# A two-layer decoder on one core: the last, quantised feed-forward stage written anew

## The diff under test

The quantised stage and the last slots of the attention stage ahead of it are edited; nothing else is.

Into the attention stage go guests: a step may be followed by a guest in a given slot. TensorE turns the weights and X there, ScalarE copies the weights, and VectorE takes the maximum of each tile of X once per slot, as its last step.

```diff
+class Turned:   # on_pe, with QX_BANK, QW_BANK = (1, 2, 0, 5), (0, 5, 6); end = SLOTS - 1
+    return {(end - 2, "project_outputs"): weights_0_1, (end - 1, "project_outputs"): chunk_0, (end, "outputs"): lambda: chunk(1),
+            (end, "turn_outputs"): weights_2, (end, "project_outputs"): chunks_2_3}
+    # on_act: copies of the turned weights
+    return {(SLOTS - 3, "rstd"): copy_0_1, (SLOTS - 1, "copy_turned"): lambda: copy_weights(2)}
 # cross_attention, on_dve
+        def largest(t, par):
+            wait(dve, s["x_new"], t + 1)
+            absmax(nc.vector, m.q_parts[:, t:t + 1], m.X[:, t, :]).then_inc(m.x_max, 1)
+                if last:
+                    run(largest, 4)
```

```diff
-    nc.tensor.transpose(psM[0:1, 0:P], m.q_col[:, 0:1], m.ident) ... matmul(psM[:, P:P + 1], m.ones_row[0:1, :], m.q_one[0:1, 0:1])
+    nc.tensor.matmul(psM[:, 0:P], m.q_col[:, 0:1].broadcast_to([P, P]), m.ident, start=True, stop=True)
+    link(v.tensor_reduce(m.q_t[:, 0:1], psM[:, 0:P], AX.X, ALU.max))
```

```diff
+def integers(buf, kind=I16):
+    return buf.bitcast(kind)[..., ::2]
+    nc.scalar.activation(m.S[:, c, :, :], integers(m.G[:, c, :, :]), ACT.Sigmoid, scale=m.q_s[:, 1:2])
-    link(v.tensor_scalar(S, S, SIG, MAGIC, ALU.mult, ALU.add)); v.tensor_scalar(S, S, MAGIC + SIG - 1, MAGIC, ALU.min, ALU.subtract)
+    v.tensor_scalar(m.S[:, c, :, :], m.S[:, c, :, :], SIG_MAX, SIG_MAGIC, ALU.min, ALU.add)
-    nc.gpsimd.tensor_tensor(...)   # 3 + 2 chunks
+    v.tensor_tensor(m.G[:, c, :, :], integers(m.S[:, c, :, :], U16), integers(m.G[:, c, :, :]), ALU.mult)      # product(c)
+    v.tensor_tensor(m.G[:, c, :, :], integers(m.G[:, c, :, :]), integers(m.U[:, c, :, :]), ALU.mult)           # product2(c)
```

```diff
+    absmax(v, m.q_parts[:, n:n + 1], m.G[:, n // NJ, n % NJ, :] if n < NP else piece(n))
+    for n in range(NP):
+        act.wait_ge(s["p_psum"], 2 * NP + n + 1)
+        shift(m.U[:, n // NJ, n % NJ, :], piece(2 * NP + n), m.q_k[:, 2:3]).then_inc(s["u_shifted"], 1)
```

The order on VectorE, from the first products to the last scale:

```diff
+    (12 gate maxima); column; up_max(0, 1); scale(1); up_max(1, 5)
+    sigmoid_integers(0); product(0); up_max(5, 8); sigmoid_integers(1); product_max(0); product(1); up_max(8, 12)
+    column; sigmoid_integers(2); scale(2); product(2); product_max(1); sigmoid_integers(3); product(3)
+    product_max(2); product_max(3); column; scale(3)
+    wait u_shifted; product2(0) in three pieces, its maximum; product2(1), maximum; (2); (3); column; scale(4)
```

More of the change, by code:

```diff
@@ L80, in __call__ @@
             step(self.at - phase, (self.cur + phase) % 2)
+        guest = self.after.get((self.at, step.__name__))
+        if guest:
+            guest()
 class Names:
@@ L433, in cross_attention @@
     vals = natural_values(nc, m, w, s, psV)
+    last = guests is not None
     def on_pool(pool):
@@ L592, in rstd @@
             tail.rstd(act, t, par)
+        after = guests.on_act(act) if last else {}
         def slot(at, cur):
-            run = Turn(at, cur)
+            run = Turn(at, cur, after)
             if biased:
@@ L1446, in _, with product @@
-            turn_max(0)
-            spread_max(0)
[L1448 to L1455, removed]
+            def product(n):
+                which, c, j = n // NP, n % NP // NJ, n % NJ
+                if n < NP and j == 0:
+                    pe.wait_ge(s["x_ready"], c + 1)
+                if n == 0:
+                    pe.wait_ge(m.qw_ready, 3)
+                if n < len(RING):
+                    if RING[n] in QX_BANK:
+                        pe.wait_ge(s["x_shifted"], QX_BANK.index(RING[n]) + 1)
+                elif n - len(RING) < NP:
+                    pe.wait_ge(s["g_copied"], n - len(RING) + 1)
+                elif n - len(RING) < 2 * NP:
+                    pe.wait_ge(s["piece_max"], n - len(RING) + 1)
+                else:
+                    pe.wait_ge(s["u_shifted"], n - len(RING) - 2 * NP + 1)
+                nc.tensor.matmul(piece(n), (w.gate, w.up, w.up)[which][:, j, :], m.xq[:, c, :], start=True,
+                                 stop=True).then_inc(s["p_psum"], 1)
@@ L1485, in apply, with gate_and_sigmoid @@
[L1485 to L1490, removed]
+            def gate_and_sigmoid(c):
+                shift(m.G[:, c, :, :], m.G[:, c, :, :], m.q_k[:, 1:2]).then_inc(s["g_shifted"], 1)
+                act.wait_ge(s["g_shifted"], c + 1)
+                nc.scalar.activation(m.S[:, c, :, :], integers(m.G[:, c, :, :]), ACT.Sigmoid,
+                                     scale=m.q_s[:, 1:2]).then_inc(s["sig_ready"], 1)
@@ L1528, in _ @@
-            apply(NC - 1)
+            for g, (t0, nt) in enumerate(GROUPS):
+                if g > 0 and ON_DVE[g - 1] < GROUPS[g - 1][1]:
+                    apply(g - 1)
+                act.wait_ge(s["var_ready"], g + 1)
+                nc.scalar.activation(m.lnvar16[:, t0:t0 + nt], m.meanvar16[:, t0:t0 + nt, 1], ACT.Ln, bias=m.eps[:, 0:1]).then_inc(s["ln_done"], 1)
+                act.wait_ge(s["ln_done"], g + 1)
+                nc.scalar.activation(m.rstd16[:, t0:t0 + nt], m.lnvar16[:, t0:t0 + nt], ACT.Exp, scale=-0.5).then_inc(s["rstd_ready"], 1)
@@ L1533, in _, with column, scale @@
             link = Chain(dve, s["step"]).link
[L1535 removed]
+            def column(parts):
                 v.tensor_reduce(m.q_col[:, 0:1], parts, AX.X, ALU.max).then_inc(s["col_ready"], 1)
[L1538 to L1543 removed]
+            def scale(k, unit=None):
@@ L1574, in _ @@
+            dve.wait_ge(m.x_max, NT)
+            column(m.q_parts[:, 0:NT])
+            scale(0)
             for c in range(NC):
@@ new lines, in _ @@
+            column(m.q_parts[:, 0:NP])
+            up_max(0, 1)
+            scale(1, x_unit)
+            link(v.tensor_scalar(m.q_u[:, 3:4], m.q_s[:, 1:2], 1.0 / SIG, None, ALU.mult))
+            g_unit = over_qmax(1, m.q_u[:, 3:4])
+            up_max(1, 5)
+            sigmoid_integers(0)
+            product(0)
+            up_max(5, 8)
+            sigmoid_integers(1)
+            product_max(0)
+            product(1)
+            up_max(8, 12)
+            column(m.q_parts[:, NP:2 * NP])
@@ new lines, in _ @@
+            sigmoid_integers(2)
+            scale(2, x_unit)
+            product(2)
+            product_max(1)
+            sigmoid_integers(3)
+            product(3)
+            product_max(2)
+            link(product_max(3))
+            column(m.q_parts[:, 0:NC])
+            scale(3, g_unit)
+            link(v.tensor_tensor(m.q_u[:, 4:5], m.q_s[:, 3:4], m.q_s[:, 2:3], ALU.mult))
+            o_unit = over_qmax(2, m.q_u[:, 4:5])
+            dve.wait_ge(s["u_shifted"], NP)
+            for c in range(NC):
+                op = product2(c)
```

361 lines of the change are left out of this document (181 added, 180 removed).

## The program it belongs to

```
act_qdq(x):  scale = max(max|x| / 32767, 1e-12); clip(round(x / scale)) * scale    # max over the WHOLE tensor
x    = act_qdq(x)
up   = act_qdq(x @ dequant(w_up).T);  gate = act_qdq(x @ dequant(w_gate).T)         # 128 -> 384
sig  = clip(round(sigmoid(gate) * 65536), 0, 65535) / 65536
gate = act_qdq(gate * sig)
o    = act_qdq(gate * up)
out  = layernorm(x_in + o @ dequant(w_down).T)
```

## The kernel as it stood

| profiled execution | |
|---|---|
| its own time | 609.74 us |
| its span, first to last instruction | 607.9 us |
| PE busy | 478.4 us (79%) |
| DVE busy | 438.0 us (72%) |
| ACT busy | 329.8 us (54%) |
| POOL busy | 245.0 us (40%) |

### Profiler output for the unedited kernel

One profiled execution on the slowest core, in us unless ns is written; L12 is line 12 of the kernel. 1 busy time (PEld: TensorE's weight loads), 2 busy tenths in 40 slices (PEclk: granted clock), 3 DMA queues, 4 the chain that ended last, 5 costly groups with the idle time before them and its releaser, 6 DMA issues. The chain is left out here.

```text
span 607.9 us, 14410 instructions
## 1 busy us (share of the span) xinstructions
PE 478.4 (79%) x5411; PEld 355.1 (58%) x5418; DVE 438.0 (72%) x900; ACT 329.8 (54%) x729; POOL 245.0 (40%) x274
## 2 busy tenths in 40 slices
PE   3888879999996885999869999989999859600035
PEld 1555557677775753767658888867777654100035
DVE  2589886788886568444556777788889746698976
ACT  1688885566664431333246666655656536925234
POOL 5666664555441124556410000068776400070500
PEclk9789895999999599999969999999999968855558
DMA  6500000000000000000000000000000000000002
GB/s 186 210 3 2 2 6 11 14 16 15 16 8 1 1 1 1 0 1 1 2 10 2 3 3 2 3 15 15 15 16 11 2 2 0 0 0 0 0 0 71
DMA packets 9817, 10.07 MB, mean 17 GB/s; under 512 B 722, under 2 KB 8978, under 8 KB 9748
## 3 DMA queue, kind: packets, MB, share of 16 engines
q1 hardware_dynamic: 9748, 9.15, 4.8%
HBM read 8.10 MB, written 1.05 MB: 15 GB/s over the span
## 5 line engine op out<-in xcount | busy, mean ns | idle before, releaser
L1249 POOL TENSOR_TENSOR e_hid<-e_gated,e_relu 128x512 f32<-128x512 f32 x32 | 40.6, 1269 | 53.8 <-DVE e_gated L1364 53.7
L1226 ACT ACTIVATE e_relu<-bank 128x512 f32<-128x512 f32 x36 | 21.5, 598 | 53.2 <-PE bank L1098 44.1
L1120 PEld LDWEIGHTS bank<-body_sb,e_hid 128*128 128x128 f32 x288 | 37.6, 195 | 21.5 <-issue 12.9
L616 DVE TENSOR_REDUCE rowmax<-bank 128x16 f32<-128x1024 f32 x32 | 39.2, 1224 | 13.9 <-PE bank L520 13.7
L130 POOL TENSOR_TENSOR xb<-X,made_bias 128x128 f32<-128x128 f32 x32 | 14.5, 456 | 81.9 <-DVE r L140 77.3
L1364 DVE TENSOR_TENSOR e_gated<-e_relu,bank 128x512 f32<-128x512 f32 x32 | 22.0, 687 | 33.4 <-PE bank L1108 21.3
L1120 PE MATMUL bank<-body_sb,e_hid 128*128 128x128 f32 x288 | 39.1, 281 | 2.5 <-DVE r L1336 1.8
L1098 PE MATMUL bank<-e_xTc,body_sb 128*128 128x512 f32 x72 | 37.8, 607 | 1.3 <-DVE e_gated L1364 1.0
L170 DVE TENSOR_SCALAR X<-r,meanvar,rstd 128x128 f32<-128x128 f32 x64 | 35.6, 557 | 3.2 <-ACT rstd L164 3.1
L242 POOL TENSOR_TENSOR a_spread_heads<-qk,head_sb 128x512 f32<-128x512 f32 x32 | 32.8, 1045 | 11.8 <-ACT qk L337 11.8
L1431 PE MATMUL bank<-head_sb,q_col 128*1 128x128 f32 x5 | 1.7, 332 | 45.2 <-DVE q_col L1537 45.2
(11 more groups left out here) (271 smaller groups left out, 1482.0 us busy)
## 6 DMA issues: line engine op xcount, KB each, us to landing
body_sb<-in_body SPq DMA_DIRECT2D x3, 946.0 KB, 11.0
kvT<-in_ctxT SPq DMA_DIRECT2D x32, 64.0 KB, 2.0
out<-X SPq DMA_DIRECT2D x4, 256.0 KB, 2.3
body_sb<-in_body SPq DMA_DIRECT2D x1, 945.5 KB, 7.5
X<-in_x SPq DMA_DIRECT2D x1, 896.0 KB, 7.6
head_sb<-in_head SPq DMA_DIRECT2D x1, 536.0 KB, 5.4
mid_sb<-in_mid SPq DMA_DIRECT2D x1, 448.0 KB, 3.6
X<-in_x SPq DMA_DIRECT2D x1, 128.0 KB, 2.1
```

The source lines that it names most:

```text
L616: nc.vector.tensor_reduce(m.rowmax[:, :], psS.rearrange("p i (h k) -> p (i h) k", k=T), AX.X, ALU.max).then_inc(s["max_done"].sem, 1)
L1120: mm = nc.tensor.matmul(psY[:, t * D:(t + 1) * D], m.hid[:, n % DEEP, t * P:(t + 1) * P], w2, start=(j == 0 and t == 0), stop=(j == MM - 1 ...
L1226: nc.scalar.activation(m.relu[:, n % DEEP, :], psZ[n % 2][:, :], ACT.Relu).then_inc(s["relu_ready"], 1)
L1249: nc.gpsimd.tensor_tensor(m.hid[:, n % DEEP, :], a, m.relu[:, n % DEEP, :], ALU.mult).then_inc(s["hid_ready"], 1)
```

## Expected

VectorE alone was taken to bound the quantised stage, sharing the bound with TensorE in attention. Terms 4.5 - 2.6 + 0.8 + 22.6 + 1.5 + 0.0 + 1.0 = 27.8 us, off 609.74, gave 582 (574 to 590).

## On the chip

Run time went down by 4.6%.

580.04 us, median of four runs (576.28 to 582.59), against 607.62 of four runs of the kernel before: ratio 0.954, 95% interval 0.946 to 0.963. Predicted was 582 (574 to 590).

A forecast was written before the change was run, and what follows sets the result against it.

The forecast's parts named there:

- scale 1 to scale 4: Core of the quantised stage: VectorE's list end to end takes 44.9 us against 67.5, a gain of 22.6.
- the start: Last apply to first product of the quantised stage: 3.26 us instead of 7.73, a gain of 4.5.
- the guests: Work moved into the attention stage's last slots: a loss of 2.6 us, from maxima and turns.
- The maxima: Sixteen maxima on VectorE in the attention stage: bounds 0 and 4.6 us, 2.0 taken as loss.
- The turns: TensorE's turns moved into the attention stage: bounds 0 and 4.3 us, 0.6 taken as loss.
- first product to scale 1: Early quantised stage: products, copies and maxima keep their pace, only the scale is shorter; a gain of 0.8 us.
- a scale: Making one scale in the quantised stage: 1.45 us instead of 2.37.
- the half chunks: Scale 4 to output products: two half-chunk operations at 0.6 us each, 1.2 against 2.76, a gain of 1.5.
- the tail: VectorE's end behind the output products: last group of two tiles instead of four, a gain of 1.0 us.
- TensorE cold in the second pass: Rival, second set of up products: at 1.2 GHz scale 3 comes 4 to 5 us late, 586 us; chance 0.14.
- The attention rival: Rival: attention stage takes all 4.6 us of maxima and about 2 more for turns, 586 us; chance 0.09.
- both 16 bit rivals: VectorE's eight chunk products: quick at 0.946 us, 576 (chance 0.06); or slow, 624 at 7.0 us each (chance 0.03).

The follow-up runs named there:

- the turns in the stage: Kernel after, with turns of X and weights and the weight copies at the quantised stage's start instead of in the attention stage: 580.86 us, ratio 0.952.
- the last (608.48 to 578.99): Kernel after, unchanged, run again beside the kernel before: 578.99 us, ratio 0.951.

## Looking back

### Why the prediction was right, and where it was not

**Right, and it carried the sum: scale 1 to scale 4.** VectorE's list, taken end to end at prices of the kernel before, gave 44.9; measured 44.7. All four kinds of operation cost what their rows said; the longer scales 3 and 4 (0.75 us over) and the overlaps of neighbouring operations, which the list left out, cancel. Its split was wrong: GpSimd 5.4 (67.48 to 62.12, shown by switching it off) and the views 10.1 (54.79 to 44.71, shown by putting the subtractions back). The 7.3 between them are for the most part VectorE's waits for ScalarE, 6.7 us that became 0.35; the sum had no such wait in it, but the prediction named it nowhere as a gain. One-step scales are about 0.9 of it. What the moved table load and the missing copies of up did singly was not separated.

**Right: the start.** 3.47 against 3.26. The table load ends at 496.95, and the first shift starts at 497.18, released by scale 0's factor. The Trainium skill puts some 1.4 us of draining behind a load (ScalarE: Activation LUTs, What ACT_TABLE_LOAD costs); it shows here as little as in the earlier trace rows. ScalarE's timeline of the kernel after, with the first copies of the products:

```profile
495.67 1.28 ACT L1576 ACT_TABLE_LOAD   x1 [1.05 <-PEq L1085]
497.18 2.78 ACT L1560 ACTIVATE q_xq<-bank,magic,q_k 128x512 f32<-128x512 f32 x4 [0.22 <-DVE q_k L1625]
500.58 0.60 ACT L1583 ACTIVATE q_G<-bank 128x512 f32<-128x512 f32 x1 [0.62 <-PE bank L1537]
502.29 0.60 ACT L1583 ACTIVATE q_G<-bank 128x512 f32<-128x512 f32 x1 [1.11 <-PE bank L1537]
504.00 0.60 ACT L1583 ACTIVATE q_G<-bank 128x512 f32<-128x512 f32 x1 [1.11 <-PE bank L1537]
504.91 0.60 ACT L1583 ACTIVATE q_G<-bank 128x512 f32<-128x512 f32 x1 [0.31 <-PE bank L1537]
```

**Wrong: the guests, -2.6 predicted, +1.6 measured.** Both terms failed. The maxima, 2.0: the bound of 16 x 0.287 gave each its full length on VectorE, but each stands in the 0.39 us from statistics to aggregate that the list had before, and all together cost 0.3 (shown by taking them out). "Both engines take turns as the bound" was not what failed: of the maxima beyond the hole two thirds show. Nor was VectorE's idle time before L616, which I had set against them, what took them up: it went from 6.2 to 6.0. The turns, 0.6: I priced them as obstacles only. They held TensorE's granted clock at 1.00 through the drain, and without them it is 2.07 us longer (shown by taking them out).

**Wrong: first product to scale 1, +0.8 predicted, -0.2 measured.** The scale gave its 0.8: column to factor is 1.68, from 513.12, where it was 2.50. "Gate products, copies and maxima keep their pace" failed: first product to column is 14.65 in place of 13.61. The copies at 500.58, 502.29 and 504.00 are 1.71 apart, the fourth 0.91 later: three products ran at 1.2 GHz. TensorE had been busy 0.39 and 0.43 us of the two us from 495 to 497 and not at all from 497 to 498; the granted clock was 1.00, then 0.56, and 0.50 from 498 to 503. The 2.04 us of idling ahead of the first product is not enough for that: with the turns in the stage the same 2.04 stand there and the products take 12.29 in place of 14.98. Idle turns in front of them took 2.7 away.

**Mis-sized: a scale,** 1.45 predicted; from the column to the factor scale 3 takes 1.67 and scale 4 1.98, for the product with a 128-column stationary operand takes 0.49 or 0.80, not 0.33.

**Mis-sized: the half chunks,** 0.75 and 0.69 instead of 0.6 each.

**Wrong: the tail, +1.0 predicted, -0.6 measured.** It was sized by the last group's tiles alone. From the last sum on, the smaller group does save 0.6 (3.20 in place of 3.80). But VectorE comes late to it. Before, VectorE waited for TensorE with its last sum, which starts 0.04 behind the output products:

```profile
601.37 0.75 DVE L1646 SCALAR_TENSOR_TENSOR X<-bank,q_s,X 128x512 f32<-128x512 f32 x1 [0.41 <-PE bank L1467]
```

After, it waits so at the second and third sum (568.77 and 571.46), and the last sum starts at 575.35, 1.25 behind the output products: the fourth group, with its own sum and statistics, stands in between. Moving norms to ScalarE alone moved the wait there.

**Rivals.** TensorE cold in the second pass did occur, at one product and scale 2 (the rows of 527.60 and 529.59: 1.88 and 0.80 us), but its last product ended 3.17 us ahead of scale 3's product (the row of 540.91): no price. The attention rival and both 16 bit rivals are excluded by 77.42 us and 1.75 us.

So the closeness of 582 to 580 is partly luck. The errors of the terms, +4.2 for the guests, -1.0 to scale 1 and -1.6 for the tail, cancel in part. The stretches behind the start gained 30.2 in the traces where 27.8 was forecast, with 0.7 of output products that may not be the edits'; 3.1 of it was taken by a slower start of the program in that execution. By medians the gain is 27.6 in the first comparison and 29.5 in the last (608.48 to 578.99).

### What to carry to other kernels

Where one engine is the bound, price its list end to end from undisturbed rows of the same shape, and count as a gain of switching a helper off only what is left after its work has come back. Before an added operation is priced by its length, look whether the list has a hole at that very place: here one maximum a slot cost next to nothing, and three cost 3 us. When work is moved from one place to another on TensorE, price the clock in both places: against the run with the turns back in the stage, the move gave 2.1 us where the turns went and cost 2.7 where they had been. Measure small effects between two marks inside the trace, behind everything that is not edited, for the medians of equal parts drift by more.

### What was not expected of the hardware

The start of the attention stage, behind 396 us or more of unedited program, lay between 396.42 and 406.09 in thirteen executions. The granted clock over the first 395 us was 0.96 in the two earliest (396.42, 397.85), 0.92 to 0.94 in the nine between, and 0.91 in the two latest (405.56, 406.09). Why the same program is granted different clocks there was not tried. VectorE's operations on one tensor pay for GpSimd beside them as much as those on two: 4.06 against 0.960, 4.97 against 1.755.
